# Causal attention on four heads at a time: row-tiled maxima, 32-column products, values stored by token

**Profile.** One profiled execution on the slowest core, in us unless ns is written; L12 is line 12 of the kernel. 1 busy time (PEld: TensorE's weight loads), 2 busy tenths in 40 slices (PEclk: granted clock), 3 DMA queues, 4 the chain that ended last, 5 costly groups with the idle time before them and its releaser, 6 DMA issues. The chain is left out here.

```text
span 2936.6 us, 41015 instructions
## 1 busy us (share of the span) xinstructions
PE 2678.4 (91%) x12304; PEld 1655.1 (56%) x12304; DVE 1614.7 (55%) x3751; ACT 1092.6 (37%) x2488; POOL 625.3 (21%) x537
## 2 busy tenths in 40 slices
PE   6999997699879998799999999999999999696988
PEld 5777776476657776344444444444444443574766
DVE  4555554566343322766766676766667662234664
ACT  3444544111022121055555455555455556211110
POOL 1333332222033331111111111111111111002220
PEclk9999998899989999599999999999999999897999
DMA  3111200322255555712333333333123320662222
GB/s 113 44 43 53 75 29 29 136 95 86 72 178 169 180 163 154 124 39 55 65 60 60 60 59 65 65 60 64 44 50 65 56 42 8 172 180 100 100 86 72
DMA packets 374714, 247.46 MB, mean 84 GB/s; under 512 B 276017, under 2 KB 282801, under 8 KB 374577
## 3 DMA queue, kind: packets, MB, share of 16 engines
q1 hardware_dynamic: 372400, 237.66, 30.8%
q0 software_dynamic: 2176, 8.39, 0.8%
HBM read 153.47 MB, written 92.27 MB: 84 GB/s over the span
## 5 line engine op out<-in xcount | busy, mean ns | idle before, releaser
L1758 ACT ACTIVATE exps_b<-banks_b 128x512 f32<-128x512 f32 (+3 forms) x1280 | 611.9, 531 | 586.1 <-PE banks_b L1676 546.1
L1776 DVE TENSOR_REDUCE piece_peaks_b<-banks_b 128x1 f32<-128x512 f32 (+3 forms) x1152 | 660.2, 598 | 306.6 <-PE banks_b L1642 300.1
L1694 PE MATMUL banks_b<-exps_b,values_b 128*33 128x512 f32 (+3 forms) x2560 | 598.6, 549 | 0.0
L1642 PE MATMUL banks_b<-keys_b,queries_b 96*128 96x512 f32 (+3 forms) x1280 | 523.6, 436 | 19.8 <-DMA keys_b<-kT 17.9
L1642 PEld LDWEIGHTS banks_b<-keys_b,queries_b 96*128 96x128 f32 x1280 | 241.7, 197 | 425.2 <-DVE piece_peaks_b L1776 223.2
L1676 PE MATMUL banks_b<-queries_b,keys_b 97*128 97x512 f32 (+3 forms) x1280 | 386.4, 382 | 27.1 <-ACT exps_b L1758 18.9
L1610 POOL TENSOR_TENSOR exps_b<-exps_b,since_b 128x256 f32<-128x256 f32 x256 | 186.6, 729 | 1052.8 <-ACT exps_b L1758 1052.5
L1676 PEld LDWEIGHTS banks_b<-queries_b,keys_b 97*128 97x128 f32 x1280 | 237.1, 195 | 95.7 <-ACT exps_b L1758 42.7
L1694 PEld LDWEIGHTS banks_b<-exps_b,values_b 128*33 128x33 f32 x2560 | 95.9, 110 | 189.3 <-issue 166.4
L989 ACT ACTIVATE xT_high_e<-banks_e 128x512 fp32r<-128x512 f32 x64 | 34.3, 601 | 341.0 <-PE banks_e L197 341.0
L57 PE MATMUL banks_e<-up_high_e,hiddenT_high_e 128*128 128x512 f32 x256 | 109.3, 427 | 43.3 <-DVE result_e L1097 35.0
(11 more groups left out here) (251 smaller groups left out, 4329.6 us busy)
## 6 DMA issues: line engine op xcount, KB each, us to landing
queries_b<-qT SPq DMA_DIRECT2D x192, 128.0 KB, 3.0
keys_b<-kT SPq DMA_DIRECT2D x192, 128.0 KB, 3.0
x_e<-x SPq DMA_DIRECT2D x16, 1024.0 KB, 5.6
result_e<-x SPq DMA_DIRECT2D x16, 1024.0 KB, 5.6
x_a<-x SPq DMA_DIRECT2D x8, 1024.0 KB, 7.5
result_a<-x SPq DMA_DIRECT2D x8, 1024.0 KB, 5.5
x<-result_a SPq DMA_DIRECT2D x8, 1024.0 KB, 4.3
x<-result_e SPq DMA_DIRECT2D x8, 1024.0 KB, 4.3
```

The source lines that it names most:

```text
L1642: pe.matmul(banks[:, piece_bank(n), 0:width], queries[e][0:ROWS, h, tile(i)], keys[e][0:ROWS, h, CHUNK * k : CHUNK * k + width], start=Tru ...
L1694: last = pe.matmul(banks[64 * h : 64 * h + WITH_SUM, PRODUCTS + c % 2, CHUNK - width :], values[e][:, j, h, :], exps[u % KEPT][:, h, 0:wid ...
L1758: act.activation(exps[u % KEPT][:, h, 0:width], banks[:, score_bank(u, h), 0:width], ACT.Exp, scale=B_SCALE).then_inc(exp_done[h], 1)
L1776: last = dve.tensor_reduce(piece_peaks[:, h, i, k : k + 1], banks[:, piece_bank(n), 0:before], AX.X, ALU.max)
```

**Old kernel.**

| | us |
|---|---|
| median of 3 runs (lowest 2928.52, highest 2935.84) | 2933.3 |
| the profiled execution's span | 2936.6 |
| PE busy in it | 2678.4 |
| VectorE busy | 1614.7 |
| ScalarE busy | 1092.6 |

**Reference program.**

```python
x = x + conv_attention(layernorm(x))          # 8 heads, blocks of 128
x = x + attn_b(layernorm(x))                  # stands between two runs of:
x = x + ffn(layernorm(x))                     # 8 experts of rank 64, the likeliest one is used

def attn_b(x):                                # 16 heads of 32
    q, k, v = (x @ Wq, x @ Wk, x @ Wv)        # each reshaped to (B, T, 16, 32)
    scores = einsum("bthd,bshd->bhts", q, k) * tril(ones((T, T)))   # later keys score 0, not -inf
    attn = softmax(scores / T ** 0.5)
    out = einsum("bhts,bshd->bthd", attn, v).reshape(B, T, 512)
    return out @ Wo
```

**Modification.**

- Eight quads of four heads take the place of 16 pairs; a unit now has four products with the keys, four exponentials, four products with the values.
- The maximum pass uses the high parts alone: 32 rows for each head, the four heads in the four row ranges of TensorE, each into a bank of its own (banks 0 to 3). VectorE takes all four in one instruction. These four banks are one buffer, which also holds the turned maxima and the turned results.
- The products with the values go to 32 partitions for each head, four heads in one bank. The sums of the weights are products of their own, with a block of ones of 32 columns, into another bank. (The code has a way to add several units' weights first on GpSimd; its lists, SHARED, are empty.)
- The products follow two units behind. The scores have two banks instead of three. Queries and keys are held once, instead of twice; 20 of 40 groups of maxima are taken ahead in the quad before, 20 in the quad itself.
- Values, later sums and context are in DRAM by token.
- The second expert layer loads and splits its weights again, instead of keeping them through the attention.

```diff
-                for dst, src in experts.constants:
-                    sp.dma_start(dst, src).then_inc(experts.constants_loaded, 16)
-                for n in range(3):
-                    experts.weights.load(sp, n)
+            for dst, src in experts.constants:
+                sp.dma_start(dst, src).then_inc(experts.constants_loaded, 16)
+            for n in range(3):
...
-                    def store_by_pair(dst, src, t, done):
-                        sp.dma_start(
-                            dst[bass.ds(pair, HEAD_PAIRS), bass.ds(token + t * P, P), :].rearrange("g p c -> p g c"),
-                            src[:, t, :].rearrange("p (g c) -> p g c", c=PAIR_DIM),
-                        ).then_inc(done, 16)
+                    def store_by_token(dst, src, done):
+                        sp.dma_start(dst[bass.ds(first, CHUNK), :].rearrange("(t p) d -> p t d", p=P), src[:]).then_inc(done, 16)
...
+        SHARED = {0: (), 1: (), 2: (), 3: ()}
...
-        exps = [sbuf(f"exps{n}", [P, 2, CHUNK]) for n in range(KEPT)]
+        exps = [sbuf(f"exps{n}", [P, QUAD, CHUNK]) for n in range(KEPT)]
+        shared = sbuf("shared", [P, QUAD, CHUNK])
+        ones = sbuf("ones", [P, B_DIM])
...
-        PIECE_BANKS, SCORE_BANKS, PRODUCTS = (0, 1, 2), (3, 4, 5), 6
...
+        SCORE_BANKS, OUT_BANK, SUM_BANK = (4, 5), 6, 7
+        TURNED_PEAKS, TURNED_OUT, TURNED_SUMS = 0, 0, 1
...
-                elif n >= RING:
-
-                    pe.wait_ge(piece_taken, PIECES * g + n + 1 - RING)
+            pe.wait_ge(constants_set, 4)
+
+
+            held = [None]
+
+            def take_ring(g, kind, back, which):
+
+                if held[0] is not None:
+                    before, quads_back, last = held[0]
+                    if before == "group":
+                        pe.wait_ge(group_taken, GROUPS * (g - quads_back) + last + 1)
+                    elif before == "peaks":
+                        pe.wait_ge(peaks_copied, QC * (g - quads_back) + last + 1)
+                    else:
+                        pe.wait_ge(norm_steps, NORM_STEPS * (QC * (g - quads_back) + last) + 2)
+                held[0] = (kind, back, which)
+
+            def group(e, g, ahead, n):
...
+                if i % TT == 0 and k == 0:
+                    pe.wait_ge(queries_high_loaded[i // TT], 16 * (q + 1))
+                    pe.wait_ge(keys_high_loaded[i // TT], 16 * (q + 1))
+                take_ring(g, "group", -ahead, n)
                 width = min(CHUNK, P * (i + 1) - CHUNK * k)
-                pe.matmul(
-                    banks[:, piece_bank(n), 0:width], queries[e][0:ROWS, h, tile(i)],
-                    keys[e][0:ROWS, h, CHUNK * k : CHUNK * k + width], start=True, stop=True,
-                ).then_inc(piece_filled, 1)
-
-            def turn_peaks(g):
-                pe.wait_ge(peaks_negated, g + 1)
...
-
-            def turn_sums(g, c):
-
-                pe.wait_ge(sums_copied, QC * g + c + 1)
+                for h in range(QUAD):
+                    rows = slice(B_DIM * h, B_DIM * (h + 1))
+                    last = pe.matmul(
+                        banks[:, h, 0:width], queries_high[rows, tile(i)],
+                        keys_high[eq][rows, CHUNK * k : CHUNK * k + width], start=True, stop=True,
+                    )
+                last.then_inc(group_filled, 1)
+
+            def turn_peaks(g, ahead, c):
+                q = g + ahead
+                take_ring(g, "peaks", -ahead, c)
+                pe.wait_ge(peaks_negated, QC * q + c + 1)
+                pe.transpose(
+                    banks[0 : QUAD * TT, TURNED_PEAKS, 0:P], minus_peaks[:, c, :].bitcast(fp32), identity[:]
+                ).then_inc(peaks_turned, 1)
+
+            def turn_sums(g, back, c):
+
+                take_ring(g, "sums", back, c)
+                pe.wait_ge(copied, 2 * (QC * (g - back) + c) + 1)
                 for t in range(TT):
-                    last = pe.transpose(banks[:, PRODUCTS + c % 2, tile(t)], sumsT[:, tile(t)], identity[:])
+                    pe.transpose(banks[:, TURNED_OUT, tile(t)], outT[:, tile(t)], identity[:])
+                pe.wait_ge(copied, 2 * (QC * (g - back) + c) + 2)
+                for t in range(TT):
+                    last = pe.transpose(banks[:, TURNED_SUMS, tile(t)], sumsT[:, tile(t)], identity[:])
                 last.then_inc(chunk_turned, 1)
 
-            def scores(e, g, u):
...
+            def scores(g, u, heads):
                 c, j = units[u]
-                if u == 0:
-                    pe.wait_ge(peak_rows_loaded, 32 * (g + 1))
-                q0 = query_start(c, j)
-                width = CHUNK * (c + 1) - q0
...
-                        pe.wait_ge(exp_done[1 - h], UNITS * g + before + 1)
+                if heads[0] == 0:
+                    if j == 0:
+                        pe.wait_ge(chunk_loaded[c], 2 * 16 * PARTS * (g + 1))
+                        pe.wait_ge(peak_row_loaded[c], 16 * (g + 1))
+                q0 = query_start(c, j) - CHUNK * c
+                for h in heads:
+
+                    wait_for(pe, exp_done, QUAD * (UNITS * g + u) + h - 1)
                     pe.matmul(
-                        banks[:, score_bank(u, h), 0:width], keys[e][0 : ROWS + 1, h, tile(j)],
-                        queries[e][0 : ROWS + 1, h, q0 : q0 + width], start=True, stop=True,
+                        banks[:, SCORE_BANKS[h % 2], 0 : CHUNK - q0],
+                        keys[0 : ROWS + 1, j // TT, h, tile(j % TT)], queries[0 : ROWS + 1, c, h, q0:],
+                        start=True, stop=True,
                     ).then_inc(scores_filled, 1)
 
...
-                width = CHUNK * (c + 1) - query_start(c, j)
-                for h in range(2):
+                    wait_for(pe, copied, 2 * (QC * g + c) - 1)
+                width = width_of(u)
+                for h in range(QUAD):
+                    rows = slice(B_DIM * h, B_DIM * (h + 1))
                     last = pe.matmul(
-                        banks[64 * h : 64 * h + WITH_SUM, PRODUCTS + c % 2, CHUNK - width :], values[e][:, j, h, :],
-                        exps[u % KEPT][:, h, 0:width], start=j == 0, stop=j == TT * c + TT - 1,
+                        banks[rows, OUT_BANK, CHUNK - width :], values[e][:, j, rows], exps[u % KEPT][:, h, 0:width],
+                        start=j == 0, stop=j == TT * c + TT - 1,
                     )
                 last.then_inc(products_done, 1)
 
...
+            def add_columns(g, c, what, width, first, last):
+
+                if first:
+                    wait_for(pe, copied, 2 * (QC * g + c))
+                for h in range(QUAD):
+                    done = pe.matmul(
+                        banks[B_DIM * h : B_DIM * (h + 1), SUM_BANK, CHUNK - width :], ones[:], what[:, h, 0:width],
+                        start=first, stop=last,
+                    )
+                done.then_inc(sums_done, 1)
+
+            def sums(g, u):
+                c, j = units[u]
+                if u not in SHARED_UNITS:
+                    first = next(n for n in range(TT * c + 1) if n not in SHARED[c])
+                    add_columns(g, c, exps[u % KEPT], width_of(u), j == first, j == TT * c + TT - 1)
+                if flushes(u):
...
+                of = quads_of(e, g, phase)
+                due = [(ahead, n) for ahead, n in groups_at(u) if ahead in of] if u < UNITS else []
+                if scored(phase):
+                    scores(g, u, (0, 1))
+                for ahead, n in due[:1]:
+                    group(e, g, ahead, n)
+                ep, gp, up = lagged(e, g, u, phase, LAG)
+                if up is not None:
+                    products(ep, gp, up)
+                if scored(phase):
+                    scores(g, u, (2, 3))
+                if up is not None:
+                    sums(gp, up)
+                for c in range(QC):
+                    ahead, turned_at = TURN_AT[c]
+                    if u == turned_at and ahead in of:
+                        turn_peaks(g, ahead, c)
+                for ahead, n in due[1:]:
+                    group(e, g, ahead, n)
+                _, _, up = lagged(e, g, u, phase, LAG + 1)
+                if up in end_unit:
+                    turn_sums(g, int(u < LAG + 1), end_unit.index(up))
+
+            for_quads(pe, at)
 
         @block.scalar
         def _(act):
...
+                        act.wait_ge(sums_done, column_sums(UNITS - 1) * quad + column_sums(before))
+                for h in heads:
+                    act.wait_ge(scores_filled, QUAD * (UNITS * g + u) + h + 1)
+                    width = width_of(u)
+                    act.activation(
+                        exps[u % KEPT][:, h, 0:width], banks[:, SCORE_BANKS[h % 2], 0:width], ACT.Exp, scale=B_SCALE
+                    ).then_inc(exp_done, 1)
...
+            def copy_out(g, c):
+                act.wait_ge(products_done, UNITS * g + end_unit[c] + 1)
+                wait_for(act, chunk_turned, QC * g + c)
```

(180 more changed lines are left out.)

538 lines of the change are left out of this document (278 added, 260 removed).

**After the run.** Slower: a run takes 3.0% more time than it did.

The change made the kernel slower: 3017.08 us (median of 4, 3015.41 to 3021.47) against 2930.91 us, a ratio of 1.0298, 95% interval 1.0283 to 1.0312. The profiled execution spans 3019.8 us.

A forecast was written before the change was run, and what follows sets the result against it. TensorE was taken to set the attention's pace: eight quads of about 127 us plus 8 us of waits, 1,080 us, saving 215; less 40 and 10, plus 10, about 175 saved, giving 2,760 us, range 2,650 to 2,890.

The forecast's parts named there:

- four heads in four column ranges run side by side: Attention products on TensorE: products for four heads take about 1.1 us instead of 1.98, the new sums another 1.1.
- the strongest way to a slower kernel: Attention: column ranges run together only in pairs; unit about 5.5 us, time near 3,140 us; chance of slower 0.10.
- the 40 us of allowance: Attention: some 40 us taken off the saving for start, end and narrow units, where more instructions are issued.
- The unit: Attention on TensorE: 512 queries for four heads take 3.7 us instead of 4.6 or so.
- The quad at 127 us: Attention on TensorE: 40 units of mean width 0.85 give about 127 us for four heads, before waits.
- The waits at 8 us a quad: Attention: TensorE waits for banks that VectorE reduces some 2.0 us at a time; 8 us added a quad.
- 85 us of exponentials a quad: Attention on ScalarE: 160 exponentials of 531 ns make 85 us, below TensorE's time for four heads.
- The second loading of the expert weights: Second expert layer: 10 us taken off the saving, with 10 added back for longer DMA rows.
- The attention before: Whole attention of the old kernel: about 1,296 us, 162 us for four heads, by the rate of its pieces.

**Why the prediction was wrong.**

The forecast was 2,760 us, a gain; measured were 3,017 us, a loss. **The main cause: the four banks of the maxima are one buffer that goes back and forth as a whole between TensorE and VectorE, and the long waits at it cost TensorE twice, once idle and once at half clock afterwards.** The attention took 1344.0 us from first to last scores instead of 1265.6; TensorE idled for 124.3 us of them (33.8 before), and the granted clock was 0.90 (0.98 before). Letting VectorE reduce 128 keys of each group instead of up to 512, with TensorE's work unchanged, took 144 us off (3,017 to 2,873 us). Handing the same four banks over in two halves, with nothing left out, took 104 us off (2,913 us), which is more than the 86 us that the change had cost. Of 23 waits of 2.4 to 2.5 us for these banks 22 were followed by a fall of the clock; in halves the same 23 waits took 1.3 to 1.4 us, and none was.

- **Would four heads in four column ranges run side by side?** The prediction said yes, and named the opposite as the strongest way to a slower kernel. It was right: eight records of 512 columns end within 1.07 us (1.1 was forecast), and the four row-tiled maxima leave after 0.44 us (0.5). The named danger didn't come, and the loss came from elsewhere. (Its price, near 3,140 us, left out the 8 us of waits a quad and the 40 us of allowance that the main sum has; with them it would be about 3,240 us.) The Trainium skill, "TensorE: Matmul & The Clock Gate", section "Measured speedup vs the span model", gives a speedup of 3.07 for four row tiles. The traces here show less, though not for the same comparison: before, two pieces of one head and 512 keys each, with 96 rows, left after 0.56 us, so four would take 1.12 us, 2.5 times the 0.44.
- **The unit.** A unit of 512 queries for four heads was put at 3.7 us and takes 3.75 us at full clock. Right.
- **The quad at 127 us.** The work of four heads was put at 40 units of 3.7 us, scaled by their mean width of 0.85; this is too low. Of the 168 us that a quad took (1344.0 / 8), 16 were idle (76.5 of 800 us) and 17 lost to the clock (0.10 of it). The 135 left are work at full clock. With VectorE reducing only 128 keys a group and the results turned earlier in the unit (1174.4 us of attention, 24.4 of 800 us idle, clock 0.97) the same sum gives 138. The turns of the results (their transposition, 0.85 us each, four a quad) and the narrow units, which do not shrink in proportion, are the likely 8 to 11 us; that was argued and not tried. That makes some 64 to 88 us over eight quads, for about 40 of which the prediction had made allowance.
- **The waits at 8 us a quad: here it failed.** The prediction saw that VectorE reduces some 2 us at a time from a buffer that TensorE can't refill meanwhile, and that the turns use the same banks, but it put a round figure of 8 us on it. The reduction itself was sized right (2.0 us forecast, 1.93 us measured on average); how often TensorE would stand behind one was not counted. Measured were 16 us idle and, with no term in the sum at all, 17 us of slow clock: 33 instead of 8, or 200 us over eight quads. The order of the list would have shown it: three of four turns of the results stand right behind a second group of maxima, so they wait for a whole reduction (13 waits of 2.5 us in 800 us).
- **The clock.** The sum has no term for it: its unit of 3.7 us is one at full clock, and the 0.97 and 0.98 of the kernel before stood beside little idle time there (25.1 of 800 us). Filling the waits before 23 turns with 368 records that add zero took 31 us off, with nothing else changed. The Trainium skill, "TensorE: Matmul & The Clock Gate", section "Part 1: The HAM clock gate", describes a gate that grants one of two clocks by how busy TensorE has lately been; the runs agree, with a granted clock of 0.50 or 1.00 in single stretches, and its mean rising from 0.90 to 0.92 by filling alone and to 0.96 by shorter waits.
- **ScalarE.** Its 85 us of exponentials a quad were taken as no limit; right. TensorE waits for it for 7.4 us of 800 with the change, which also has one score bank less, against 14.7 before.
- **The rest.** The second loading of the expert weights and the new layout in DRAM were to cancel out. After the last scores the kernel takes 426 us instead of 433, ahead of the first it takes 12 us more. The attention before was put at 1,296 us, by the rate of its pieces, and is 1,266 from first to last scores, which took another 30 us from the gain that was forecast.

So the sum goes, in us, 2,760 + 200 (waits and clock) + about 24 to 48 (the quad's work beyond the allowance) + 30 (the attention before), which is within some 25 us of the 3,017 measured.

**What to carry to other kernels.**

Where one engine fills a buffer and another empties it, a larger group saves instructions but lengthens the time for which the buffer belongs to the other side; ask who wants it next, and look twice at anything that needs the same banks right behind the fill. Moving it away helped less here (28 us) than handing over by halves, which cost VectorE 22 us more work in the attention (757.9 instead of 735.7 us) and still made the kernel 104 us faster. In this kernel the clock cost TensorE about as much again as the idle time itself (134 and 124 us of the attention), so a wait as long as the ones here (2.4 to 2.5 us) should be priced at more than its idle time.

**What the runs showed of the hardware.**

- A wait of 2.47 us, with another of 0.45 us close behind, was followed by some 6 us at 1.2 GHz: eight records of 512 columns took 1.93 us, then again 1.07. In all, 22 of 23 waits of 2.4 to 2.5 us ahead of a turn of the results were followed by such a fall, and none of 23 waits of 1.3 to 1.4 us at the same place with the banks handed over in halves.
- Two kernels with much the same idle time had different clocks: 57.4 of 800 us idle with waits of up to 1.9 us for the reduction and a clock of 0.92 (waits of the turns filled), 60.2 us idle with waits of at most 1.4 us and a clock of 0.96 (halves). The length of a single wait doesn't decide alone either: in the kernel after, all 11 waits of 1.1 to 1.4 us ahead of a turn of the maxima were followed by a fall, and of 15 waits of 1.2 to 1.9 us ahead of a group of maxima only 7.
- More work made the kernel faster: 368 records of float32 products that add zero, laid into the waits, took the time from 3,017 to 2,986 us.
- Four column ranges of 32 take float32 products as well as two of 33 did: eight records within 1.07 us, against four within 1.05 us.
